# Record stage of a two-layer graph kernel: feature product over 128 rows, and no indirect DMA for empty items

**Profiler page.** One profiled execution on the slowest core, in us unless ns is written; L12 is line 12 of the kernel. 1 busy time (PEld: TensorE's weight loads), 2 busy tenths in 40 slices (PEclk: granted clock), 3 DMA queues, 4 the chain that ended last, 5 costly groups with the idle time before them and its releaser, 6 DMA issues. The chain is left out here.

```text
span 5448.3 us, 148027 instructions
## 1 busy us (share of the span) xinstructions
PE 4429.7 (81%) x31167; PEld 3421.4 (63%) x31168; DVE 2914.6 (53%) x14511; ACT 2719.0 (50%) x6664; POOL 3219.4 (59%) x3336
## 2 busy tenths in 40 slices
PE   1377766766666676669999999999999999978886
PEld 1366666666656666656666666666666666666665
DVE  6666666666666666753333333333333333355556
ACT  4366555555555655643333333333333333378787
POOL 0477777777777777526676676676676666500000
PEclk6566676666677666765555555555555555599998
DMA  3133333333333333215555555555555555467776
GB/s 89 32 55 55 54 54 55 55 54 55 55 55 55 55 55 55 42 41 122 122 122 124 121 122 122 122 124 123 123 124 121 122 123 121 105 169 191 191 191 162
DMA packets 767395, 536.51 MB, mean 98 GB/s; under 512 B 554525, under 2 KB 567780, under 8 KB 767040
## 3 DMA queue, kind: packets, MB, share of 16 engines
q1 hardware_dynamic: 661376, 316.99, 29.8%
q0 software_dynamic: 105792, 217.53, 15.6%
HBM read 420.90 MB, written 116.00 MB: 99 GB/s over the span
## 5 line engine op out<-in xcount | busy, mean ns | idle before, releaser
L812 POOL DMA_INDIRECT records<-rec,to x1653 | 1610.0, 974 | 772.9 <-issue 764.6
L434 POOL DMA_INDIRECT rows<-node_table,meta x1653 | 1583.2, 958 | 535.5 <-issue 477.7
L866 PE MATMUL ps_g<-wm,feat 64*128 64x128 f32 x3624 | 1439.1, 499 | 0.0
L866 PEld LDWEIGHTS ps_g<-wm,feat 64*128 64x128 f32 x3624 | 906.6, 310 | 354.7 <-issue 354.7
L834 ACT ACTIVATE rec<-ps_g 128x512 f32<-128x512 f32 x453 | 270.5, 597 | 1511.1 <-PE ps_g L866 1511.1
L889 DVE TENSOR_TENSOR place<-ps_p,base 128x200 f32<-128x200 f32 x453 | 166.2, 367 | 1437.7 <-PE ps_p L857 1393.9
L865 PE MATMUL ps_g<-first,hot_t 128*128 x5436 | 909.1, 306 | 0.0
L517 PE MATMUL ps_o<-rows,wgt 128*128 128x130 f32 x3624 | 798.6, 388 | 69.7 <-DVE wgt L608 65.6
L499 PE MATMUL ps_x<-identb,rows 128*128 128x128 bf16 x3624 | 404.4, 280 | 538.9 <-DMA rows<-node_table,meta 524.5
L517 PEld LDWEIGHTS ps_o<-rows,wgt 128*128 128x128 f32 x3624 | 685.9, 282 | 85.6 <-DVE wgt L608 80.1
L499 PEld LDWEIGHTS ps_x<-identb,rows 128*128 128x128 bf16 x3624 | 306.3, 127 | 622.7 <-DMA rows<-node_table,meta 606.1
(11 more groups left out here) (177 smaller groups left out, 5611.6 us busy)
## 6 DMA issues: line engine op xcount, KB each, us to landing
rec<-records SPq DMA_DIRECT2D x453, 258.0 KB, 3.0
dsts<-dst_h SPq DMA_DIRECT2D x453, 256.0 KB
feat<-feat_h SPq DMA_DIRECT2D x453, 128.0 KB
rows<-node_table,meta POOLq DMA_INDIRECT x1653
records<-rec,to POOLq DMA_INDIRECT x1653
meta<-meta_h SPq DMA_DIRECT2D x907, 4.0 KB
node_table<-second SPq DMA_DIRECT2D x1, 3275.0 KB, 23.4
xt_sb<-xt SPq DMA_DIRECT2D x1, 3200.0 KB
```

The lines of the kernel that those rows point to most:

```text
L434: pool.indirect_dma_start(out=rows[:, s, j, :], out_offset=None, in_=g.table_d, in_offset=bass.IndirectOffsetOnAxis(ap=meta[:, s, j, 0:1], ...
L812: pool.indirect_dma_start(out=g.rec_d, out_offset=bass.IndirectOffsetOnAxis(ap=to[:, s, j:j + 1], axis=0), in_=rec[:, s, j, :], in_offset= ...
L866: mm = nc.tensor.matmul(to_j, feat[:, s, j * P:(j + 1) * P], g.wm2[:, :], start=False, stop=True)
```

**Timings so far.**

- time of the profiled execution / its span: 5450.1 / 5448.3 us
- TensorE, weight loads, GpSimd busy: 4429.7, 3421.4, 3219.4 us
- VectorE, ScalarE busy: 2914.6, 2719.0 us
- window 420 to 2150 us (first layer): TensorE busy 1198.32 of 1730 us, clock 0.68
- window 3000 to 4600 us (record stage): TensorE busy 1600 of 1600 us, clock 0.50
- window 4850 to 5300 us (sum stage): TensorE busy 375.96 of 450 us, clock 1.00

**Reference program.**

```python
# x (6250, 128); src, dst (206250,), sorted by dst; two edge attributes (206250, 32)
h = x @ W.T                                            # layer 1: attention over edges
e = leaky_relu((h @ a_left.T)[src] + (h @ a_right.T)[dst], 0.2)
alpha = softmax of e over the edges of one dst
x = layernorm(x + segment_sum(h[src] * alpha, dst))
msg = concatenate([x[dst], edge_attr_32, edge_attr_32_n2], axis=1)   # layer 2
agg = segment_sum(msg, src)
x = layernorm(x + 0.5 * (agg @ Wm + bm) + (x @ Wr + br))
```

**Modification.** The feature tile and the feature weights grow from 64 to 128 partitions, with zeros in the upper 64, so the feature product runs over 128 rows. The count of filled chunks is no longer raised to at least one, so an item without edges issues no gather and no scatter; since the loader can then no longer tell from the scatters that a slot is free, it waits for two more semaphores.

```diff
-                           (g.wmr[:, 0:D], wm[0:D, :]), (g.wm2[:, :], wm[D:D + FE, :]), (g.wmr[:, D:2 * D], wr),
+                           (g.wmr[:, 0:D], wm[0:D, :]), (g.wm2[0:FE, :], wm[D:D + FE, :]), (g.wmr[:, D:2 * D], wr),
...
+            nc.vector.memset(g.wm2[FE:P, :], 0.0)
             dve.wait_ge(s_hc, groups)
...
-                    link(nc.vector.tensor_scalar(g.filled[:, :], g.filled[:, :], 1, None, ALU.max))
...
-        feat = sb("feat", [FE, SLOTS, IT])
+        feat = sb("feat", [P, SLOTS, IT])
...
                 if again:
+                    sp.wait_ge(s_src, k - SLOTS + 1)
+                    sp.wait_ge(s_rec, k - SLOTS + 1)
+                    sp.sem_inc(s_free, 1)
                     sp.wait_ge(scattered[s], moved)
...
-                sp.dma_start(feat[:, s, :], feat_h[:, bass.ds(e0, IT)]).then_inc(edge_in[s], 16)
+                sp.dma_start(feat[0:FE, s, :], feat_h[:, bass.ds(e0, IT)]).then_inc(edge_in[s], 16)
...
+            pe.wait_ge(s_blank, 1)
             skewed(pe, step)
...
+            nc.vector.memset(feat[FE:P, :, :], 0.0).then_inc(s_blank, 1)
             skewed(dve, step)
...
-        g.wm2 = sb("wm2", [FE, D])
+        g.wm2 = sb("wm2", [P, D])
```

More of the change, by code:

```diff
@@ L776, in record_stage @@
         (s_rel, s_src, s_far, s_out_of, s_shift, s_blk, s_of, s_ranked, s_place, s_base, s_mine, s_pos, s_to,
-         s_apart, s_hot_t, s_got, s_rec, s_pass) = (
+         s_apart, s_hot_t, s_got, s_rec, s_pass, s_blank, s_free) = (
             sem(f"rc_{n}") for n in ("rel", "src", "far", "outside", "shifted", "blk", "of", "ranked", "place", "base", "mine",
-                                     "pos", "to", "apart", "hot_t", "got", "rec", "pass"))
+                                     "pos", "to", "apart", "hot_t", "got", "rec", "pass", "blank", "free"))
         block = ctx.enter_context(nc.Block())
```

**Forecast.** Without the row-change gaps TensorE falls below GpSimd, whose scatter issue becomes the bound. Scatters give back 190 us and empty items at the end about 38 us: 5450 - 228 gives 5222, predicted as 5220 us, range 5190 to 5300.

**Outcome.** New time over old: 0.9618, so faster.

The kernel after the change takes 5241.11 us (median; 5240.57 to 5243.93), the kernel before, run beside it, 5449.6 us: a ratio of 0.9618 with a 95% interval of 0.9602 to 0.9635, so 3.8% faster. The forecast was 5220 us with a range of 5190 to 5300. The profiled execution has a span of 5242.1 us, 206.2 us under the 5448.3 us of before.

The account below looks back on a forecast made before the run.

Parts of the forecast that it names:

- seven of them: Record stage, TensorE: gaps before feature and join weights, 354.7 and 303.8 us, 1.45 us an item, price of changing 64/128 rows.
- GpSimd becomes the bound: Record stage: without the gaps TensorE needs less time an item than GpSimd, which could issue scatters at about 1.28 us.
- the forecast was 190: Record stage: some 1640 scatters with edges go from 1.396 to about 1.28 us each, giving back 190 us.
- TensorE's own need: Record stage: an item without gaps takes about 5.22 - 1.45 = 3.8 us on TensorE, whatever the clock does.
- The strongest counter-case: Record-stage weight loads: gap belongs to bf16/32-bit change and stays, wider loads add 0.05 us a product; 5490 us; slower 0.06.
- the term for the empty items at the end of the stage: Record stage's end: 13 or so empty items go from 5.22 to 3.8 us, some six hide behind last scatters; 38 us.
- The empty items' DMAs: First layer: the empty gathers stand behind other waits, so leaving them out gives almost nothing.

**Why the prediction was right, and where it missed.**

**The main cause.** Each change between 64-row and 128-row operation held up TensorE's weight loads for 0.20 to 0.22 us, eight times an item, some 760 us in the record stage. The prediction counted seven of them, 354.7 us before the feature loads and 303.8 us before the join loads, together 658.5 us; the eighth stands before the first load of the next item (453 times, 101.2 us), as in the kernel before:

```profile
3405.83 0.10 PEld L852 LDWEIGHTS ps_p<-of,tri 128*128 128x128 bf16 x1 [0.22 <-issue]
```

With the feature product over 128 rows the gaps before the feature loads went from 354.7 to 0.0 us and those before the join loads from 303.8 to 55.6 us. With the wide product alone, and empty items issuing DMAs as before, the kernel took 5239.24 us, like the whole change (5241.11); with only the empty items' DMAs left out and the 64-row product kept it took 5452.64 us, like before, and the gaps were back at 355.0 and 304.1 us. With 64 rows kept but the products set in pairs, so that the row count changes four times an item, the gaps fell to 380 us, half of 760, there was none between two 64-row products, and the kernel took 5253.09 us. The Trainium skill's page TensorEngine Tiling (Array Packing), under Key Properties, says that changing the tiling mode drains TensorE. If 64 and 128 rows are two such modes, a gap stands at each change by that rule and none between products of one mode; the traces agree, with 0.20 to 0.22 us at each change and none between two 64-row products.

**Why 760 us of gaps gave 209 us.** The prediction said that GpSimd becomes the bound, and it did. Before, TensorE set the pace: its items followed each other 5.22 us apart all through the stage, and 439 items with edges at 5.22 us make 2291.6 us, where the trace has 2290.06 us from the first to the last of their scatters. Scatters went from one per 1.398 us to one per 1.285 us over 1638 steps, 185.6 us; the forecast was 190. GpSimd then runs without a break, 0.97 us of scatter and 0.30 us to the next, while TensorE is busy for 65% of the stage. That GpSimd sets the pace, three runs show. With the products in pairs TensorE was busy for 94% of 1300 us at a granted clock of 0.50, and the scatters stayed at 1013 in that stretch. With each item's loads issued about one item earlier ScalarE waited 229 us less for them, and the time moved by 5 us, within the intervals. With a fill added on GpSimd ahead of each item's scatters, the scatters with edges took 560.8 us longer, 1.28 us an item, and the kernel 5793.9 us, so the fill came out at the end in full.

**TensorE's own need** without the gaps was put at 3.8 us an item, whatever the clock does. At 1.2 GHz it came out at 3.7 to 3.8 us, and in part by luck: 5.22 us less all eight gaps, 1.68 us, would be 3.54 us, but the gap left out of the sum and the time that the wider product takes back cancel. At 2.4 GHz, which the clock now reaches at times, an item takes about 2.0 us (from 4535.70 us), so the clock does count. Neither moved the forecast for the items with edges, as both lie under GpSimd's 2104.5 / 439 = 4.79 us.

**The strongest counter-case**, that the gap belongs to the change between bf16 and 32-bit weights and stays, is refuted: these loads still alternate, and the 0.2 us gaps are gone. Its one true part is that the wider loads are longer, 0.55 us where two took 0.50; at 1.2 GHz three joins and a feature product take 0.85 us, where 1.16 us less the two gaps, 0.42 us, means 0.74 us. Its time of 5490 us does not follow from its own term: 0.05 us on each of 1812 products would be 91 us, not 40.

**The step that missed** is the term for the empty items at the end of the stage. The prediction put 38 us there: 13 items at 5.22 us before, and after it seven at 3.8 us, with six more hidden behind the last scatters (by these figures it is 41 us). There are 14 of them, and the stretch from the last scatter with edges to the sum stage went from 73.06 to 48.71 us, 24.4 us. TensorE had not run six items ahead: 11 items started their products after the last scatter, where 12 had before. They started 3.4 us apart (4531.04 to 4564.79 us), with VectorE waiting 0.7 to 2.7 us for the feature load of each item, so the last of them started 35.2 us after that scatter and not 62.3 us. That gave 27 us and the shorter last item some 3 us, and some 5 us came back at the end of the stage (below). The scatters gave 185.6 us of the 190, and the remaining 3.9 us to the forecast are the start of the record stage, at 2425.04 and not 2421.12 us; in the other profiles, with and without the wide product, it lies between 2420.0 and 2425.2 us, so it is not laid to the change. The memset of 2.62 us there hides behind the first loads.

**The empty items' DMAs** were forecast to give almost nothing in the first layer. With the 64-row product kept and only these DMAs left out, the first scatter comes at 2421.66 us, where it came at 2421.12, and the whole time has a ratio of 1.0006 (0.9996 to 1.0016).

**What to carry to other kernels.**

A short idle time before weight loads that the profile lays to "issue" and to no semaphore, and that stands only where operands of different row counts meet, can be a price for each meeting, as it was here: count every meeting, the one at the border of an item too, and remove them by padding with zeros or by setting like products side by side. Before counting the gain, look for the engine that is nearly as busy: it takes over, and only the distance down to its pace arrives. A long wait on the page for a load may be the shadow of a slower engine behind it; lengthen that engine's work and see whether the time follows.

**What the runs showed that was not expected.**

- The granted clock in the record stage. With 64-row products it stood at 0.50, with TensorE busy for 1600 of 1600 us before the change and for 94% with the products in pairs; with 128 rows it had a mean of 0.78 at a busy share of 65%. The Trainium skill's page TensorE: Matmul & The Clock Gate, Part 1, says that the gate goes by how busy TensorE has been recently. By the busy share of the trace it went the other way here, so the measurement decides, and that share alone does not foretell the clock. That share also counts the gaps: a feature product's records in the kernel before last 0.79 us (from 3405.11 us) and run on through the 0.22 us before the next load. What held the clock at 0.50 with the 64-row products stays open. It cost the scatters nothing: there are 1013 in 1300 us at either clock.
- The end of the record stage. From the last feature product's start to the sum stage's first load there are 5.9 us before the change (4778.3 to 4784.24) and 6.6 us with the wide product alone, but 11.4 us after the change (4566.8 to 4578.25) and 11.6 us with only the empty items' DMAs left out. The traces show where: GpSimd's drain instruction at the end of the stage, behind which that load comes, took 2.27 us in both runs in which empty items scatter, and 8.39 to 8.41 us in all five in which they do not. So leaving out those scatters gave back some 5 us there; why the drain is longer stays open.
- A fill of 0.55 us on GpSimd between two scatters, waited for, lengthened the step by 1.22 us.
